# Graph-attention stage: some edge rows picked from SBUF by one-hot products in place of indirect DMAs, and the expert layers unrolled beside it

## The diff under test

Of the 32 columns of each group, the last 6 (in the last four groups the last 12) are no longer gathered. A node number is split into its low 9 bits and the rest. At the start VectorE splits the table in SBUF into three bf16 parts whose sum is the float32 value, and the low bits of the picked columns go through a transposition to DRAM. For each group SyncE loads them back as one row on all partitions, VectorE compares it with the numbers of 4 x 128 low places, which gives one-hot matrices in bf16, and TensorE multiplies these with the three table parts: 12 products of 208 columns (13 high places x 16 features) per picked column. VectorE then masks the right high place, sums over the 13, and computes the attention logits anew from the 16 features. The experts move into `stage_attend` and are unrolled in place of loops; the exponents stand behind the first four Gelus in place of all eight, the input has two buffers, and SyncE stores the outputs.

```diff
+XU = STEPS * EXPERTS
+UN = FC * 2
+LOW = 9
+LB = 1 << (LOW - 7)
+HIGH = -(-NT // LB)
+PICKS = [6 if k < XU else 12 for k in range(NG)]
+PICKED = [sum(PICKS[:k]) for k in range(NG + 1)]
+PMAX = max(PICKS)
+class Picker:
...
+    def keep_lows(self, sp):
+        sp.dma_start(self.att_s[:, :], row_of(self.pg.a["att_src"].rearrange("h e -> (h e)"), GF)).then_inc(self.att_ready, 16)
+        sp.wait_ge(self.lowT_ready, 1)
+        for m, (n0, n) in enumerate(self.blocks):
+            sp.dma_start(self.low_d[n0:n0 + n, :], self.lowT[0:n, m, :]).then_inc(self.low_stored, 16)
+        sp.wait_ge(self.low_stored, 16 * len(self.blocks))
+    def load_lows(self, sp, k):
+        if k >= 2:
+            sp.wait_ge(self.hot_ready, LB * (k - 1))
+        n = PICKS[k] * P
+        rows = self.low_d[PICKED[k]:PICKED[k + 1], :].rearrange("n p -> (n p)")
+        sp.dma_start(self.lows[k % 2][:, 0:n], row_of(rows, n)).then_inc(self.lows_ready[k % 2], 16)
+    def split(self, dve):
...
+        ch(V.tensor_copy(self.table[0][:, :, :], rows))
+        ch(V.tensor_tensor(out=rest, in0=rows, in1=self.table[0][:, :, :], op=ALU.subtract))
+        ch(V.tensor_copy(self.table[1][:, :, :], rest))
+        ch(V.tensor_tensor(out=rest, in0=rest, in1=self.table[1][:, :, :], op=ALU.subtract))
+        ch(V.tensor_copy(self.table[2][:, :, :], rest))
...
+    def hots(self, dve, k):
+        n = PICKS[k] * P
+        dve.wait_ge(self.lows_ready[k % 2], (k // 2 + 1) * 16)
+        for q in range(LB):
+            self.nc.vector.tensor_scalar(out=self.hot[:, q, 0:n], in0=self.lows[k % 2][:, 0:n], scalar1=self.pg.low_place[:, q:q + 1],
+                                         scalar2=None, op0=ALU.is_equal).then_inc(self.hot_ready, 1)
+    def products(self, pe, k):
+        pe.wait_ge(self.hot_ready, LB * (k + 1))
+        for t in range(PICKS[k]):
+            g = PICKED[k] + t
+            if g >= 2:
+                pe.wait_ge(self.pick_out, g - 1)
+            for q in range(LB):
+                for s in range(3):
+                    rows = self.table[s][:, q:NT:LB, :]
+                    n = len(range(q, NT, LB)) * GF
+                    last = self.nc.tensor.matmul(self.banks[g % 2][:, 0:n], self.hot[:, q, t * P:(t + 1) * P], rows,
+                                                 start=(q == 0 and s == 0), stop=(q == LB - 1 and s == 2), skip_group_check=True)
+            last.then_inc(self.pick_ready, 1)
+    def pick(self, dve, k, got):
+        V, n = self.nc.vector, PICKS[k]
+        ch = Chain(dve, self.steps, 2 * k)
+        for t in range(n):
+            g = PICKED[k] + t
+            dve.wait_ge(self.pick_ready, g + 1)
+            V.scalar_tensor_tensor(out=self.masked[:, t, :, :], in0=self.pg.high_place[:, :].unsqueeze(2).to_broadcast([P, HIGH, GF]),
+                                   scalar=self.high[:, g:g + 1],
+                                   in1=self.banks[g % 2][:, 0:HIGH * GF].rearrange("p (j c) -> p j c", c=GF),
+                                   op0=ALU.is_equal, op1=ALU.mult).then_inc(self.pick_out, 1)
+        dve.wait_ge(self.pick_out, PICKED[k + 1])
...
+        mine = got[:, GC - n:GC, :]
+        part = self.masked[:, 0:n, 0, :]
+        ch(V.tensor_reduce(out=mine[:, :, 0:GF], in_=self.masked[:, 0:n, :, :].rearrange("p n j c -> p n c j"), axis=AX, op=ALU.add))
+        ch(V.tensor_tensor(out=part, in0=mine[:, :, 0:GF], in1=self.att_s[:, :].unsqueeze(1).to_broadcast([P, n, GF]), op=ALU.mult))
+        V.tensor_reduce(out=mine[:, :, GF:ROW], in_=part.rearrange("p n (h e) -> p n h e", h=HEADS), axis=AX, op=ALU.add
+                        ).then_inc(self.picked, 1)
 def stage_attend(pg):
...
             @block.sync
...
+                for k in range(NG):
+                    if k + 2 < NG:
+                        picker.load_lows(sp, k + 2)
                     sp.wait_ge(scaled_ready, k + 1)
+                    sp.dma_start(pg.sums_d.rearrange("(p c) k -> p c k", p=P)[:, k * GC:(k + 1) * GC, :],
+                                 scaled[k % 2][:, :, :]).then_inc(stored[k % 2], 16)
+                    if 1 <= k <= XU:
+                        i, e = divmod(k - 1, EXPERTS)
+                        sp.wait_ge(yp_out, k * ST)
+                        sp.dma_start(node_rows(pg.y_d[e], i), y[e % 2][:, :, :]).then_inc(y_stored[e % 2], 16)
...
             @block.gpsimd
...
-                    for t in range(GC):
+                    for t in range(GC - PICKS[k]):
                         pool.indirect_dma_start(out=got[k % 2][:, t, :], out_offset=None, in_=pg.table_d,
...
+            @block.scalar
...
+                    for n in range(UN):
+                        f, h = n // 2, n % 2
+                        act.wait_ge(hp_ready, k * UN + n + 1)
+                        nc.scalar.activation(hT[e % 2][:, f, h * HN:(h + 1) * HN], hp[n % 4][:, :], ACT.Gelu,
+                                             bias=b1[:, e, f:f + 1]).then_inc(hidden_out, 1)
+                        if n == UN // 2 - 1:
+                            exponents(k)
...
+            @block.tensor
...
+                picker.turn_lows(pe)
+                hands.tensor(pe, 0, HEADS)
+                picker.products(pe, 0)
+                for k in range(NG):
+                    if k < XU:
+                        up(k)
+                    if 1 <= k <= XU:
+                        down(k - 1)
+                    if k + 1 < NG:
+                        picker.products(pe, k + 1)
+            @block.vector
...
+                picker.split(dve)
...
+                picker.hots(dve, 0)
+                picker.pick(dve, 0, got[0])
...
+                for k in range(NG):
+                    chunk(k)
+                    if k + 1 < NG:
+                        picker.hots(dve, k + 1)
+                    if 1 <= k <= XU:
+                        outputs(k - 1)
+                    if k + 1 < NG:
+                        picker.pick(dve, k + 1, got[(k + 1) % 2])
```

More of the change, by code:

```diff
@@ L109, in setup @@
     pg.start_row = pg.keep("start_row", [P, NT], I32)
+    pg.low_place, pg.high_place = pg.keep("low_place", [P, LB]), pg.keep("high_place", [P, HIGH])
     pg.order = pg.keep("order", [P, RUN], I32)
@@ L678, in stage_places @@
         small = pb("small", [P, NT])
-        made, steps = pg.sem("s_made"), pg.sem("s_steps")
+        made, places_made, steps = pg.sem("s_made"), pg.sem("s_places_made"), pg.sem("s_steps")
         ends_ready, start_ready, holds_ready = pg.sem("s_ends_ready"), pg.sem("s_start_ready"), pg.sem("s_holds_ready")
@@ L698, in _ @@
                                allow_small_or_imprecise_dtypes=True).then_inc(made, 1)
+                nc.gpsimd.iota(pg.low_place[:, :], pattern=[[P, LB]], base=0, channel_multiplier=1,
+                               allow_small_or_imprecise_dtypes=True).then_inc(places_made, 1)
+                nc.gpsimd.iota(pg.high_place[:, :], pattern=[[1, HIGH]], base=0, channel_multiplier=0,
+                               allow_small_or_imprecise_dtypes=True).then_inc(places_made, 1)
                 for t in (back, ahead, wrap):
@@ L1674, with __init__, columns, turn_lows @@
 DEST_STEPS = 3 + 2 * HEADS + 1 + 4 + HEADS
+XU = STEPS * EXPERTS
[7 more added lines that the diff above has]
+class Picker:
+    def __init__(self, pg, sb, banks):
+        self.pg, self.nc, self.banks = pg, pg.nc, banks
+        n = PICKED[NG]
+        self.blocks = [(m, min(P, n - m)) for m in range(0, n, P)]
+        self.low_i, self.high_i = sb("low_i", [P, n], I32), sb("high_i", [P, n], I32)
+        self.low, self.high = sb("low", [P, n]), sb("high", [P, n])
+        self.lowT = sb("lowT", [P, len(self.blocks), P])
+        self.lows = [sb(f"lows{b}", [P, PMAX * P]) for b in range(2)]
+        self.hot = sb("hot", [P, LB, PMAX * P], BF16)
+        self.table = [sb(f"table{s}", [P, NT, GF], BF16) for s in range(3)]
+        self.masked = sb("masked", [P, PMAX, HIGH, GF])
+        self.att_s = sb("att_s", [P, GF])
+        self.low_d = pg.dram("low_d", [n, P]).ap()
+        (self.low_ready, self.low_turned, self.lowT_ready, self.low_stored, self.att_ready, self.split_steps, self.hot_ready,
+         self.pick_ready, self.pick_out, self.steps, self.picked) = (pg.sem("p_" + s) for s in (
+             "low_ready", "low_turned", "lowT_ready", "low_stored", "att_ready", "split_steps", "hot_ready",
+             "pick_ready", "pick_out", "steps", "picked"))
+        self.lows_ready = [pg.sem(f"p_lows_ready{b}") for b in range(2)]
+    def columns(self, v):
+        both = []
+        for k0, k1 in ((0, XU), (XU, NG)):
+            part = v[:, k0 * GC:k1 * GC].rearrange("p (k c) -> p k c", c=GC)[:, :, GC - PICKS[k0]:GC]
+            both.append((part, slice(PICKED[k0], PICKED[k1]), PICKS[k0]))
+        return both
+    def keep_lows(self, sp):
[11 more added lines that the diff above has]
+    def split(self, dve):
+        V, pg = self.nc.vector, self.pg
+        ch = Chain(dve, self.split_steps)
+        for part, at, x in self.columns(pg.order):
```

(202 more changed lines are left out.)

117 lines of the change are left out of this document (removed).

## The computation

```python
h = (x_flat @ W_gat).reshape(M, HEADS, NUM_EXPERTS)          # 4 heads x 4
a_src = (h * att_src).sum(-1)
a_dst = (h * att_dst).sum(-1)
e = leaky_relu(a_src[src] + a_dst[dst], negative_slope=0.2)
e_max = segment_max(e, dst, num_segments=M)
ee = exp(e - e_max[dst])
denom = segment_sum(ee, dst, num_segments=M)
alpha = ee / (denom[dst] + 1e-16)
msg = h[src] * alpha[:, :, None]
agg = segment_sum(msg, dst, num_segments=M).reshape(M, HEADS * NUM_EXPERTS) + b_gat
scores = _layernorm(agg, ln_gamma, ln_beta).reshape(M, HEADS, NUM_EXPERTS).mean(1)
topk_s, topk_i = top_k(scores, TOP_K)
w = softmax(topk_s, axis=-1)
for ei in range(NUM_EXPERTS):
    g = jnp.where(topk_i == ei, w, 0.0).sum(-1)
    hh = gelu(x @ W1[ei] + b1[ei], approximate=False)
    out = out + g[..., None] * (hh @ W2[ei] + b2[ei])
```

## Baseline

| | before |
|---|---|
| median of 3 runs | 3185.77 us (3184.98 to 3186.89) |
| the profiled execution: own time / span | 3180.7 / 3179.0 us |
| granted TensorE clock, mean of the span | 0.828 |
| PE, DVE, ACT, POOL busy | 67%, 49%, 28%, 63% |
| gathers of the GAT stage (L1728) | 1024, from about 1670 to 2980 us |

### Its profile

The page is one execution under the profiler, slowest core; times in us unless marked ns, Lnnn a source line. Parts: engine busy times, 40 slices in busy tenths (PEclk is TensorE's granted clock), DMA queues, the critical chain, the costliest instruction groups (busy, mean ns, idle before and its releaser), DMA issues. The chain is left out here.

```text
span 3179.0 us, 32714 instructions
## 1 busy us (share of the span) xinstructions
PE 2123.5 (67%) x10346; PEld 1638.7 (52%) x10351; DVE 1570.2 (49%) x3491; ACT 880.3 (28%) x1368; POOL 1987.5 (63%) x1946
## 2 busy tenths in 40 slices
PE   5779999999999999576536666666666666620200
PEld 4667888888887888333433444444444444420200
DVE  4537878888888884633634222222222222221267
ACT  3434444444444444342211222222222222200000
POOL 2157777777777777100247777777777777777620
PEclk9989999999999999898557888888888888865555
DMA  7455555555555554111653222222222222221528
GB/s 169 139 176 153 169 164 166 167 162 162 165 159 160 156 160 147 44 58 46 185 161 79 42 53 41 53 41 53 41 53 41 53 41 53 41 41 18 174 81 285
DMA packets 265822, 346.10 MB, mean 109 GB/s; under 512 B 72779, under 2 KB 211936, under 8 KB 265396
## 3 DMA queue, kind: packets, MB, share of 16 engines
q1 hardware_dynamic: 122947, 176.24, 16.9%
q0 software_dynamic: 73536, 114.10, 15.5%
q10 hardware_dynamic: 69168, 53.61, 5.8%
HBM read 257.30 MB, written 86.48 MB: 108 GB/s over the span
## 5 line engine op out<-in xcount | busy, mean ns | idle before, releaser
L1728 POOL DMA_INDIRECT a_got<-table_d,order x1024 | 989.1, 966 | 318.7 <-issue 311.8
L1128 POOL DMA_INDIRECT e_xg<-xb_d,src_i x784 | 843.1, 1075 | 264.5 <-issue 239.1
L2133 PE MATMUL x_hp<-x_xT,x_w 128*128 128x448 f32 x896 | 398.3, 606 | 268.6 <-ACTq L2098 257.2
L1258 PE MATMUL e_pre<-e_w_edge,e_eaT 128*128 128x256 f32 x1568 | 400.2, 401 | 63.6 <-DVE e_msg L1188 60.0
L2143 PE MATMUL x_yp<-x_w,x_hT 128*128 128x256 f32 x1568 | 362.1, 393 | 110.2 <-DVE x_y L2168 108.1
L2133 PEld LDWEIGHTS x_hp<-x_xT,x_w 128*128 128x128 f32 x896 | 188.4, 215 | 471.5 <-ACTq L2098 292.8
L1262 PE MATMUL e_part<-e_hot,e_msg 128*128 128x128 f32 x3136 | 391.5, 276 | 25.9 <-ACT e_msg L1154 24.5
L2143 PEld LDWEIGHTS x_yp<-x_w,x_hT 128*128 128x128 f32 x1568 | 308.6, 198 | 167.0 <-DVE x_y L2168 110.9
L1262 PEld LDWEIGHTS e_part<-e_hot,e_msg 128*128 128x128 f32 x3136 | 373.9, 192 | 36.9 <-ACT e_msg L1154 31.6
L1258 PEld LDWEIGHTS e_pre<-e_w_edge,e_eaT 128*128 128x128 f32 x1568 | 302.9, 202 | 116.2 <-issue 75.9
L2168 DVE TENSOR_TENSOR x_y<-x_yp,x_b 128x256 f32<-128x256 f32 x196 | 82.6, 425 | 470.0 <-PE x_yp L2143 467.6
(11 more groups left out here) (360 smaller groups left out, 2703.9 us busy)
## 6 DMA issues: line engine op xcount, KB each, us to landing
e_ea<-edge_attr SPq DMA_DIRECT2D x97, 512.0 KB
y_d<-x_y ACTq DMA_DIRECT2D x28, 896.0 KB
c_y<-y_d SPq DMA_DIRECT2D x28, 896.0 KB, 10.7
a_got<-table_d,order POOLq DMA_INDIRECT x1024
e_xg<-xb_d,src_i POOLq DMA_INDIRECT x784
sums_d<-a_scaled SPq DMA_DIRECT2D x32, 384.0 KB
xn_d<-n_xn SPq DMA_DIRECT2D x7, 896.0 KB, 8.2
xb_d<-n_xb SPq DMA_DIRECT2D x7, 896.0 KB, 6.7
```

The costliest lines, as they stand in the source:

```text
L1128: pool.indirect_dma_start(out=xg[g % XG][:, t, :], out_offset=None, in_=pg.xb_d, in_offset=bass.IndirectOffsetOnAxis(ap=pg.src_i[:, g, t:t ...
L1258: last = nc.tensor.matmul(pre[q // 2][:, q % 2 * 2 + t, :], eaT[g % 2][:, 2 * q + t, :], w_edge[:, :], start=True, stop=True)
L1728: pool.indirect_dma_start(out=got[k % 2][:, t, :], out_offset=None, in_=pg.table_d, in_offset=bass.IndirectOffsetOnAxis(ap=pg.order[:, k * ...
L2133: last = nc.tensor.matmul(hp[n % 4][:, :], w1[:, e, c, f * P:(f + 1) * P], xT[:, c, h * HN:(h + 1) * HN], start=(c == 0), stop=(c == KC - 1))
```

## A guess before measuring

The prediction took the loop through VectorE and TensorE, about 37.5 us a turn, to bound early groups: 78 us saved there plus 13 us in late groups, less 5 us for the start, about 87 us less: 3098 us, range 3015 to 3180.

## Measured

New time over old: 0.9273, so faster.

The kernel after takes 2954.75 us (median of 4 runs, 2951.73 to 2956.12) against 3186.28 us before: ratio 0.9273, 95% interval 0.9256 to 0.9289, so 231.5 us less. The profiled execution has a span of 2954.4 us, the mean granted clock is 0.887 (0.828 before), and PE, DVE, ACT and POOL are busy 78%, 63%, 30% and 61% of the span.

What follows compares the result with a forecast made beforehand.

Steps and rivals of the forecast that it cites:

- GpSimd alone: GAT stage: with 216 gathers fewer at 1.26 us each, GpSimd needs 32.8 us per early group, 25.2 us per late one.
- The step that failed: Early groups: GpSimd's pace is missed because moved work loops through VectorE and TensorE, about 37.5 us a turn, saving 78 us.
- sums behind the last product: VectorE's sums in one turn of an early group: 3 us.
- group, with the wait for its exponents: VectorE's group in one early turn: 13 us, 7 of work, the rest waiting for exponents behind four Gelus.
- comparisons: VectorE, early group: four comparisons of 768 elements, 0.9 us each, 3.6 us of a turn.
- five output tiles: Output tiles in one turn of an early group: 9 us.
- products, to the last of them out of PSUM: TensorE, early group: 72 products of 208 columns, 0.10 to 0.16 us each, 7 to 11 us; 9 in the turn.
- turn: One pass of the VectorE and TensorE loop per early group: sums, group, comparisons, output tiles and products, about 37.5 us.
- TensorE alone: TensorE's work per early group: about 27 us for the experts, plus 7 to 11 us for 72 products.
- The last four groups: Late groups without experts run in series: group 8, comparisons 6.5, products 18, sums 4: 37 us each, saving 13 us.
- The start: The serial start of the changed stage costs about 5 us.
- The other side: Rival: clock falls or VectorE stalls add up; product 0.17 us, turn 42 us, kernel about 3240 us; chance of slower 0.15.

## Review

### Why the prediction was wrong

The kernel got faster by 231.5 us (2954.75 us); the forecast was a gain of 87 us (3098 us, range 3015 to 3180).

**The main cause of the outcome** is that 216 of 1024 gathers are gone and the gathers still set the pace. They follow each other every 1.25 to 1.26 us before and after; a group of 32 columns started every 40.34 us before, a group with 26 gathers starts every 32.68 us after, which over 27 distances is 207 of the 224.6 us between the two profiled spans. With four picks in place of six (28 gathers), and so less work on VectorE and TensorE, the kernel took 3040.73 us, 86 us more. What was forecast for GpSimd alone, 32.8 us an early group, is what came (32.79 us behind the first).

**The step that failed** is the one after it: that this pace would be missed, since the new loop (TensorE's products, VectorE's sums and group, its comparisons, the output tiles) would take 37.5 us a turn. With eight more columns of each group left out, so that no gather is waited for, the loop takes 31.4 us. That step alone is 27 x (37.5 - 32.7) = 130 of the 143 us between the forecast and the measured time. The terms:

| us | forecast | measured, loop alone |
|---|---|---|
| sums behind the last product | 3 | 3.4 |
| group, with the wait for its exponents | 13 | 10.1 |
| comparisons | 3.6 | 2.4 |
| first output tile out | not counted | 0.5 |
| five output tiles | 9 | 8.7 |
| products, to the last of them out of PSUM | 9 | 6.3 |
| turn | 37.6 | 31.4 |

- *The group.* Its work is near the forecast (7.6 us against 7), but it waits 2.6 us for the exponents, not 6; in the whole change, where it starts 3 us later for its gathers, only 0.5. From the end of the products the exponents take 8.6 us: four of the eight tiles of the first projection (6.2), the last Gelu (0.6), the table switch (1.3) and the exponents (0.4). The higher granted clock can account for about 1 us, half of what the eight tiles gained, whose busy time fell from 398.3 / 28 = 14.2 to 342.1 / 28 = 12.2 us. The forecast gave no working for its 6 us, so where the rest went stays open. The rows of the projection (records, then busy us, mean ns, idle time), before and after:

```profile
L2133 PE MATMUL x_hp<-x_xT,x_w 128*128 128x448 f32 x896 | 398.3, 606 | 268.6 <-ACTq L2098 257.2
```

```profile
L1942 PE MATMUL a_hp<-a_xT,a_w 128*128 128x448 f32 x896 | 342.1, 540 | 0.0
```

- *The products.* The 72 of a group take 6.06 us from their start to that of the next matmuls, 0.084 us each. The forecast of 0.10 to 0.16 was drawn from a float32 record of 128 columns (0.125 us), a poor stand-in for a bf16 product: per column 0.98 ns against 0.43 (nine of the twelve products of a picked column have 192 columns, three 208, on average 196). The Trainium skill, in "TensorE: Matmul & The Clock Gate", section "Wait — 56ns, not 53.3ns?", gives columns / 2.4 GHz + 2.5 ns from start to start at the higher level of the clock. By that an estimate for 196 columns is 84.2 ns, and the trace agrees.
- *The clock.* It was taken as it stood, 0.84, or expected to fall. With the products in the gaps the granted clock beside the experts is 0.98, that is, nearly always the 2.4 GHz level. With the exponents put back behind all eight Gelus TensorE waited 6.9 us in each turn, the clock of the stretch was 0.90 (0.77 in the output tiles behind that wait), and the same 40 records of output tiles took 11.47 us instead of 8.90. How much of the gain would be left at the old clock was not tried by itself.
- *The comparisons.* 0.6 us each from start to start, where the row of a two-input operation of another stage had given 0.9.
- *TensorE alone.* By the forecast's own figures, about 27 us for the experts and 7 to 11 for the products, TensorE alone would have needed 34 to 38 us, more than the gathers' 32.8. In the loop alone it works 24.4 us for the experts and 6.1 for the products, 30.5 of 31.4 us.

The group, the products and the comparisons are 1 to 3 us of a turn each. Together they moved the loop from above the gathers' 32.5 us to below, and with that the gathers, not the loop, are the limit: the saving of an early group is 7.7 us and not 2.8.

**What was right.** Before, the gathers were the limit and the experts hid behind them. The order is no gain in itself: with it alone and all 32 columns gathered, the kernel took 3177.6 us (ratio 0.9982, 0.9973 to 0.9992). But it is a condition: with the picks and the exponents behind all eight Gelus the turn was 40.0 us and the kernel took 3149.67 us. The last four groups were forecast as a series of comparisons, products, sums and scans, 37 us each and 13 us saved in all. They are such a series, and none of them waits for gathers: the last two distances are 31.9 and 31.3 us, and the two ahead of them, which still hold expert work that the forecast left out, 39.3 and 40.9. That is 143.3 us, 18 us saved, where 4 x 20 gathers need 100. That is where most of the gain that 216 x 1.25 = 270 us would allow was lost. The start cost 3 us, against a forecast of 5.

**The other side** of the forecast, a falling clock or stalls of VectorE, a loop of 42 us and a time of about 3240 us, did not come: the clock rose. Even with the late exponents the turn was 40.0 us.

### What to carry to other kernels

When work moves off the engine that sets the pace onto engines with gaps, compute both limits and compare them: the old engine's remaining issue time and the length of the new loop. Where they lie as close together as 32.8 and 37.5 us did here, the forecast is a choice between two prices, and the range has to hold both. Price the loop's terms from rows of the same type where there are any, and allow for another clock: here, with the gaps filled, the granted clock rose from 0.84 to 0.98 and the first projection, unchanged, fell from 14.2 to 12.2 us a group. Then look for the next limit. With six picked columns of 32 the gathers need 32.8 us and the loop 31.4; a seventh would take 1.25 us from the gathers and add at least 12 x 0.084 = 1.0 us to the loop, so by this estimate, which no run tried, six is near the balance. And look at what stands ahead of a short operation in the queue of another engine: with the picks in place, the exponents behind eight Gelus instead of four cost 195 us, while the whole new order without picks was worth 5 us.

### What the runs showed of the hardware

A gather takes GpSimd 0.94 us when VectorE is still, and 2.2 us beside VectorE's long scans with two inputs in SBUF. The start of the stage in the kernel after, GpSimd first, then VectorE:

```profile
1681.37 2.21 POOL L1890 DMA_INDIRECT a_got<-table_d,order  x1 [0.30 <-issue]
1683.88 2.20 POOL L1890 DMA_INDIRECT a_got<-table_d,order  x1 [0.30 <-issue]
```

```profile
1680.54 2.29 DVE L1977 TENSOR_TENSOR_SCAN a_fresh<-a_keep,a_heads 128x1024 f32<-128x1024 f32 x1
...
1683.05 2.29 DVE L1977 TENSOR_TENSOR_SCAN a_fresh<-a_keep,a_heads 128x1024 f32<-128x1024 f32 x1
```

Each of the four gathers that begin inside these scans ends about 0.75 us after its scan does (1683.58 against 1682.83 us). The Trainium skill, in "SBUF — State Buffer", section "Who interferes with whom", says that a VectorE instruction with two SBUF inputs contends with a GpSimd instruction that reads SBUF. The trace agrees, if a gather, whose offsets lie in SBUF, counts as such an instruction. In the loop (2000 to 2400 us), where VectorE's scans take 0.29 us each, a gather takes 0.957 us in the mean and 1.40 us at most, so there it costs little.

A switch between the tables of Gelu and Exp costs ScalarE 1.28 us each way, so twice a group, and less than 0.05 us beside it: with the late exponents the last Gelu ended at 2032.21 us, the switch ran from 2032.23 to 2033.51, and the exponents began at 2033.52. It is on the path only where VectorE waits for the exponents.
